# One weight-tile store per quantization slot, at the slot's end, and the first slot of an attention block emitted behind the first scores

## What was changed

`quant_slot` now stores tile k-6 at the end of every slot, behind its stage A; it stored at the slot's start before, and the first slot of a block stored nothing and left two stores to the second. The first slot of a block is emitted behind the scores of the first half; it was emitted ahead of the load of the queries. The second, third and fourth slots stay where they were.

```diff
-    def quant_slot(self, k, do_store=True):
-        if do_store:
-            while self._store_next <= k - 6 and self._store_next < 64:
-                self.quant_tile_store(self._store_next)
-                self._store_next += 1
+    def quant_slot(self, k):
         if 0 <= k - 1 < 64:
             self.quant_stageB1(k - 1)
             self.quant_stageB2(k - 1)
...
         if k < 64:
             self.quant_stageA(k)
+        if 0 <= k - 6 < 64:
+            self.quant_tile_store(k - 6)
...
-        self._store_next = 0
-
-        def pump1(do_store=True):
+        def pump1():
             if qslot_next[0] < 70:
-                self.quant_slot(qslot_next[0], do_store)
+                self.quant_slot(qslot_next[0])
                 qslot_next[0] += 1
...
         for ic in range(NQT):
             p = ic % 2
-            pump1(False)
             t_q = em("sync", lambda e, ic=ic, p=p: e.dma_start(
                 out=s.q_stage[p][:], in_=s.q_hbm[ic]),
...
+            pump1()
             t_mA = em("vector", lambda e: e.tensor_reduce(
```

## The program it belongs to

```python
def fake_quant_weight(w, bits=8):
    qmax = 2.0 ** (bits - 1) - 1
    scale = jnp.max(jnp.abs(w)) / qmax
    wq = jnp.clip(jnp.round(w / scale), -qmax - 1, qmax) * scale
    return w + jax.lax.stop_gradient(wq - w)
...
h = _layernorm(x, axis=-1) * (1 + ca) + sa
# attention: e = q ak^T, alpha = softmax(e), out = alpha u
x = x + ga * _L0_attn_ref(h, Wk, Wq, Wv, Wa, Wb)
h = _layernorm(x, axis=-1) * (1 + cb) + sb
# FFN: W_fc (4096 x 1024), gelu, W_proj (1024 x 4096), both fake-quantized
x = x + gb * _L0_ffn_ref(h, W_fc, ..., W_proj, ...)
```

## Where the time went without the edit

| what | value |
|---|---|
| median of the timed runs | 3137.68 us (3134.86 to 3140.5) |
| the profiled execution | 3139.49 us |
| its span on the slowest core | 3137.9 us |
| busy: PE, DVE, ACT, POOL | 54%, 32%, 24%, 13% |
| chain that ended last: PE, DMA, DVE, ACT, issue, POOL | 36%, 22%, 14%, 11%, 11%, 4% |
| L1118, scores of the first half: busy; idle before | 145.0 us; 139.7 us, of it 113.4 us for `q_stg<-q_sc` |
| L1152, row maximum of the second half, in three successive blocks, starts | 1606.44, 1680.47, 1753.24 us |

### Profiler output for the unedited kernel

One profiled execution on the slowest core, in us unless ns is written; L12 is line 12 of the kernel. 1 busy time (PEld: TensorE's weight loads), 2 busy tenths in 40 slices (PEclk: granted clock), 3 DMA queues, 4 the chain that ended last, 5 costly groups with the idle time before them and its releaser, 6 DMA issues.

```text
span 3137.9 us, 24605 instructions; the slowest of 8 cores (3116.8 to 3137.9 us)
## 1 busy us (share of the span) xinstructions
PE 1704.0 (54%) x7994; PEld 752.6 (24%) x7994; DVE 996.9 (32%) x1745; ACT 758.7 (24%) x1290; POOL 421.8 (13%) x557
## 2 busy tenths in 40 slices
PE   4520404265656565444455444444451895959698
PEld 1110101122223222222222222222220332323233
DVE  3423433344445523443433333333331011020201
ACT  2311010322222313333332222222221303122130
POOL 0001212133331101111111111111110000000000
PEclk9855757587878777777777777777775997979899
DMA  4514242322222201121111111111114312212130
GB/s 143 171 39 140 77 127 74 115 69 66 69 66 70 73 24 37 67 74 57 67 57 57 61 60 54 57 57 57 57 44 176 93 42 81 67 58 77 67 94 27
DMA packets 90838, 233.36 MB, mean 74 GB/s; under 512 B 23860, under 2 KB 23989, under 8 KB 90696
## 3 DMA queue, kind: packets, MB, share of 16 engines
q1 hardware_dynamic: 64440, 160.32, 16.6%
q0 software_dynamic: 26272, 71.47, 6.6%
HBM read 193.85 MB, written 37.88 MB: 74 GB/s over the span
## 4 chain that ended last, share of the span: by engine, by line
PE 36%; DMA 22%; DVE 14%; ACT 11%; issue 11%; POOL 4%; SPq 1%; DVEq 1%; ACTq 0%; POOLq 0%
PE pE L1421 8%; PE pO L1463 7%; DMA amst<-wfc_in 6%; PE pO L1215 5%; PE pE L1118 5%; PE pE L1143 4%; DMA wpjq_sc<-qbf 4%; ACT h_stage L742 3%; DMA amst<-wpj_in 3%; DMA wm<-wmod_in 2%; POOL qt L949 2%; DMA wfcq_sc<-qbf 2%; PE pE L755 2%; DMA q_stg<-q_sc 2%; DVE amx L634 2%
## 5 line engine op out<-in xcount | busy, mean ns | idle before, releaser
L1421 PE MATMUL pE<-h,wfcst 128*128 128x512 bf16 x1024 | 246.4, 384 | 3.7 <-DVE lora L1401 3.7
L1463 PE MATMUL pO<-wpj_sb,hid 128*128 128x512 bf16 x1024 | 226.4, 379 | 15.8 <-DVE outb L1479 12.1
L1118 PE MATMUL pE<-ak_fm,q_stg 128*128 128x512 bf16 x512 | 145.0, 453 | 139.7 <-DMA q_stg<-q_sc 113.4
L949 POOL TENSOR_TENSOR qt<-qt,qkf 128x1024 f32<-128x1024 f32 x64 | 149.8, 2341 | 506.7 <-ACT qkf L943 506.7
L1084 PE MATMUL pT<-idb,alphaA 128*128 128x128 bf16 x256 | 26.3, 265 | 258.9 <-DVE alphaT L1092 252.9
L634 DVE TENSOR_REDUCE amx<-amst 128x1 f32<-128x256 f32 x256 | 106.6, 417 | 184.7 <-DMA amst<-wfc_in 113.6
L1215 PE MATMUL pO<-u_tm,alphaT 128*128 128x512 bf16 x512 | 148.2, 461 | 15.1 <-DVE alphaT L1092 15.1
L755 PE MATMUL pE<-h_stage,wkaT 128*128 128x512 bf16 x512 | 128.7, 419 | 30.0 <-ACT h_stage L742 30.0
L631 POOL DMA_DIRECT2D amst<-wfc_in x128 | 69.2, 540 | 490.1 <-DVE amx L639 348.1
L1463 PEld LDWEIGHTS pO<-wpj_sb,hid 128*128 128x128 bf16 x1024 | 97.7, 98 | 137.9 <-issue 24.5
L1436 ACT ACTIVATE hid<-pE,bfc_col 128x512 bf16<-128x512 f32 x128 | 88.0, 687 | 176.3 <-PE pE L1429 176.2
(11 more groups left out here) (187 smaller groups left out, 2592.2 us busy)
## 6 DMA issues: line engine op xcount, KB each, us to landing
wfcst<-wfcq_sc SPq DMA_DIRECT2D x128, 256.0 KB, 2.6
wm<-wmod_in SPq DMA_DIRECT2D x32, 768.0 KB, 4.4
x_st<-x_in SPq DMA_DIRECT2D x48, 512.0 KB, 3.7
amst<-wfc_in POOLq DMA_DIRECT2D x128, 128.0 KB, 2.7
amst<-wpj_in POOLq DMA_DIRECT2D x128, 128.0 KB, 2.5
wst<-wfc_in SPq DMA_DIRECT2D x32, 512.0 KB, 3.6
wst<-wpj_in SPq DMA_DIRECT2D x32, 512.0 KB, 4.3
wfcq_sc<-qbf POOLq DMA_DIRECT2D x32, 256.0 KB, 2.4
```

Of the source, the lines that this page charges most:

```text
L949: t_dd = em("gpsimd", lambda e, qt=qt, qkf=qkf: e.tensor_tensor(out=qt[:], in0=qt[:], in1=qkf[:], op=OP.subtract), waits=[("s", t_kf)], in ...
L1118: t_eA = em("tensor", lambda e, oc=oc, jb=jb, p=p: e.matmul(out=s.pE[:, jb * 512:(jb + 1) * 512], lhsT=s.q_stage[p][:, oc * 128:(oc + 1) * ...
L1421: t_mm = em("tensor", lambda e, ic=ic, oc=oc, p=p, sl=sl: e.matmul(out=s.pE[:, sl * 512:(sl + 1) * 512], lhsT=wfcst[p][:, ic * 128:(ic + 1 ...
L1463: t_mm = em("tensor", lambda e, tt=tt, vc=vc, hc=hc: e.matmul(out=s.pO[:, vc * 512:(vc + 1) * 512], lhsT=hid[:, hc * 512 + tt * 128:hc * 5 ...
```

## On the chip

Change in run time: -7.2%.

The kernel after takes 2917.44 us (median of 11 runs, 2907.02 to 3017.1), the kernel before, run beside it, 3138.91 us (median of 10). The ratio is 0.9277, 95% interval 0.926 to 0.9294: 7.2% faster, or 0.0723 x 3139 = 227 us.

What follows compares the result with a forecast made beforehand. No engine was full; a chain of hand-overs between engines bounds each block. 8.3 + 4.1 + 1.5 - 1.7 - 1.4, nearly 11, taken as 10 us for 16 blocks, cut 3137.7 to 2980 us, range 2940 to 3035 (8 in 10).

Steps and rivals of the forecast that it cites:

- The query load: Before a block's first scores: load issued one slot earlier, so nearly all of TensorE's 8.27 us wait per block goes.
- ScalarE's wait for a store: At ScalarE's bf16 write: it no longer waits for a store just issued; 144.0 us, mostly slack, counted 1.5 us a block.
- The pair of stores: Behind the first row maximum: VectorE's two stores in a row before the second slot's work leave, 4.1 us a block gained.
- the new store ahead of the row maximum: First slot's transposes and copy come between scores and row maximum; cost about 1.7 us a block with hand-overs.
- copies ahead of the alpha copies: Two copies of 0.7 us each now stand before the alpha copies on the block's path; cost 1.4 us a block.
- The rounding: In the sum over a block's path: nearly 11 us a block was taken as 10 for 16 blocks, some 160 us.
- The rival: Slots' round trip through VectorE, ScalarE, GpSimd sets the block; added copy costs 16 times 1.7 us, about 3165 us; within 2%: 0.07.

## Review

### Why the direction was right and the time too high

The kernel before took 3139 us, the kernel after is 227 us faster (2917 us, ratio 0.9277); 2980 us with a range from 2940 to 3035 had been predicted, 160 us faster. The main cause is the load of the queries: moved ahead of the first slot's weight load by itself, it made the kernel 140 us faster (ratio 0.9555). ScalarE's bf16 write, no longer held by a store that it does not need, is worth 51 us by itself, and the stores' new places the 40 us that these two edits together leave.

- **The query load: right.** It was said that 8.3 us a block would go, 133 us over 16 blocks. Measured alone 140 us, and the idle time before the first scores, 139.7 us before, fell to 8.5. With everything changed but the place of the load and of the first slot, 126 of the 227 us were missing.

- **ScalarE's wait for a store: the step that failed.** The prediction had its 144 us as "mostly slack" and counted 1.5 us a block, 24 us. Given a wait for only the store whose buffer it reuses, and nothing else changed, the kernel took 3088.11 us, 51 us less (ratio 0.9837), twice the count. The price was read from one block, in which tiles of the first weight are stored, and laid on all 16. The nine intervals of that kind gained 7 us together, where 1.5 us each makes 14: there the wait was slack even beyond the count. The six others, in which tiles of the second weight are stored (late blocks), gained 44. The stores of the second weight land after 3.4 us in place of 2.4, and the list of waits had 145.1 us more under their name, which the prediction left out. In those blocks the late write held up the conversion behind it in ScalarE's list, and a block took 78.6 us where the others took 72; with that wait alone cut, all but the first took about 71.7.

- **The pair of stores: right in place, its balance too low.** Removing the second slot's two stores was put at 4.1 us a block, less 1.7 for the new store ahead of the row maximum, less 1.4 for copies ahead of the alpha copies: 1.0 us, 16 us in all. The stretch behind the maximum fell by 4.0 us in early blocks and 4.8 in late ones, where the second copy waited longer for the first transfer. The copy that left the head of the third slot, 0.7 us, had not been counted. The new store cost 1.1 us in the block that was read, not 1.7, and the two copies 0.6 each. That is 4.0 + 0.7 - 1.1 - 1.2 = 2.4 early and, with 4.8 in place of 4.0, 3.2 late. The load and ScalarE's wait together gave 187 us (ratio 0.9403); 40 us are left to the pair and what moved with it. How they divide stays open: with the pair put back the kernel after took 2948.82 us, which is 35 us by the ratio (0.939, an interval from 19 to 53 us), but the 15 blocks of its profiled execution were only 16.7 us longer together than those of the kernel after.

- **The rounding.** The sum was nearly 11 us a block and was taken as 10, 13 us that no row asked for. 7 us for the load, 27 for the write, 24 for the pair and what moved with it, and 13 for the rounding are 71 us, where 67 were missed: the gains of the load and of ScalarE's write overlap by 4.

- **The rival did not come.** If the slots' round trip through VectorE, ScalarE and GpSimd had set the block, the earlier scores would only have waited later. With the load moved alone, the interval between second row maxima fell from 71.9 to 64.6 us in the early blocks and from 78.6 to 68.9 in the late ones: little was lost elsewhere.

### What to carry to other kernels

Where no engine is full, read the block as one chain and price each link; gains on different links can then add, as they did here (140 and 51 us gave 187). But price a link in every kind of block that the loop has: list the period block by block, and where it jumps, read a block on either side before you call a wait slack. Two habits of emission made the waits here: a transfer that needs nothing new stood in an in-order queue behind one that waits, and a wait "for all so far" included a transfer that had just been started. Waiting for one store of several on a shared counter was possible here because the copy for each store waits until all earlier stores have landed, so that only one is under way at a time.

### What the runs showed that was not expected

- Stores of the same 256 KB landed after 2.4 us (first weight) and 3.4 us (second, in 256-byte pieces) before; with the single stores of the kernel after, 2.3 and 2.9 us. GpSimd was also longer at the issue of a store of the second weight, 0.90 against 0.55 us.
- The load of the queries landed after 4.2 us before and 5.1 us after (medians). It now runs beside other transfers, and in late blocks the scores still start 2.0 us behind the alpha transposes, against 0.8 in early ones.
- Between the first and the last row maximum of the second half the granted clock rose from 0.72 to 0.77 of full speed, while TensorE was busy for 61% of that time in place of 49%; yet the first scores' matmuls only went from a mean of 453 to 447 ns, 2.5 us over all 512. From one block to another they swing more, and with the granted clock: in the kernel before, a block's 32 matmuls took 8.35 us at a mean of 0.84 and 9.31 us at 0.75. Such swings are as large as the 0.9 us that the narrower wait alone took out of the other links of an early block, and may be what hid it.
